# A transformer block on one core: summing the last six second-layer chunks token tile by token tile, one extra GpSimd addition, and block 1's scores in two halves

### What is the reference?

```python
def _ln(x, g, b):
    m = x.mean(-1, keepdims=True)
    v = ((x - m) ** 2).mean(-1, keepdims=True)
    return (x - m) / jnp.sqrt(v + 1e-05) * g + b

q = x @ Wq.T + pe[:, None, None, :]              # S=512, H=W=4, D=512
q5 = jnp.swapaxes(q.reshape(4, 4, 512, 8, 64), 2, 3)
k_t = jnp.swapaxes(q5, 3, 4)
bmm_qk = jnp.einsum('hwink,hwijm->hwinm', q5 * scale, k_t)
qk = softmax(bmm_qk, axis=-1)
qk = jnp.einsum('hwink,hwijm->hwinm', qk, k_t)
attn_weights = softmax(qk, axis=-1)
out = jnp.einsum('hwijk,hwikn->hwijn', attn_weights, q5)
attn_out = out.reshape(512, 4, 4, 512) @ Wfc.T
o1 = _ln(x + attn_out, g1, be1)
ffn = relu(o1 @ W1.T + b1) @ W2.T + b2           # W1: 2048x512, W2: 512x2048
return _ln(o1 + ffn, g2, be2)
```

### What was edited?

In the last block, the hidden values of chunks 10 to 15 are kept in the free x buffers; `ffn1` runs on through chunk 15, and then all 18 matmuls of token tile 0 follow, then those of tile 1, and so on. VectorE's last layer norm goes through a tile's whole work before the next tile's. GpSimd has an addition that nobody reads, behind block 1's maximum. In the prologue ScalarE copies four `wrB` rows ahead of the first weight split and takes one pass of squares ahead of the copies of `oT`; TensorE computes block 1's scores in two halves around the transposes of block 0's normed rows.

```diff
@@ shared tiles
+        spare = sb("spare", [P, NT])
+        NTAIL = 6
+        hhi_tail = xb[:, 0].rearrange("p t f -> p (t f)").bitcast(f16).rearrange("p (k n) -> p k n", n=TB)
+        hlo_tail = xb[:, 1].rearrange("p t f -> p (t f)").bitcast(f16).rearrange("p (k n) -> p k n", n=TB)
@@ gpsimd
             inv_std(0, mv_ready, 0)
             token_max(1)
+            pool.tensor_scalar(spare[:, :], half[:, 1], EPS, None, ALU.add)
             inv_std(0, mv_ready, 1)
@@ scalar
+            def hidden_kept(g, j):
+                k = j - (NJ - NTAIL)
+                act.wait_ge(ffn1_done, g + 1)
+                if k == 0:
+                    act.wait_ge(y_ready, NT * NB)
+                act.activation(hhi_tail[:, k], hps[j % 2][:, :], ACT.Relu,
+                               bias=b1S[:, j:j + 1], scale=c1).then_inc(hhi_ready, 1)
+                act.wait_ge(hlo_ready, g - 1)
+                act.activation(hf[:, j % 2], hps[j % 2][:, :], ACT.Relu,
                                bias=b1S[:, j:j + 1], scale=c1).then_inc(hf_ready, 1)
...
             act.activation(wfcS[:, :], acc[3][:, :], ACT.Copy).then_inc(wfcS_ready, 1)
+            for h in range(4):
+                copy_wr(h)
             act.wait_ge(r0_done, 1)
             act.wait_ge(scales_ready, 1)
             high_w1(0)
-            for h in range(4):
-                copy_wr(h)
             act.wait_ge(y_ready, NT)
...
             for h in range(4, NH):
                 copy_wr(h)
+            squares_w2(2)
             for t in range(NT):
                 act.wait_ge(zT_done, t + 1)
...
-            squares_w2(2)
             squares_w2(3)
...
-                    if front or j < NJ - 1:
+                    if front or j < NJ - NTAIL - 1:
                         hidden(NJ * b + j + 1, (j + 1) % NJ)
+                    elif j < NJ - 1:
+                        hidden_kept(NJ * b + j + 1, j + 1)
@@ vector
+            def hidden_low_kept(g, j):
+                dve.wait_ge(hf_ready, g + 1)
+                dve.wait_ge(hhi_ready, g + 1)
+                k = j - (NJ - NTAIL)
+                dve.tensor_tensor(hlo_tail[:, k], hf[:, j % 2], hhi_tail[:, k], ALU.subtract).then_inc(hlo_ready, 1)
...
                     dve.bn_aggr(mv[:, 1, t], bn[:, 1, t]).then_inc(mv2_ready, 1)
-                for t in range(NT):
                     dve.wait_ge(mv2_ready, NT * b + t + 1)
                     dve.scalar_tensor_tensor(y2[:, t], y2[:, t], mv[:, 1, t, 0:1], g2B[:, :],
                                              ALU.subtract, ALU.mult).then_inc(z2g_ready, 1)
@@ tensor
+            scores_1(0, 2)
             for t in range(NT):
                 te.wait_ge(z_ready, t + 1)
                 for c in range(NC):
                     mm = te.transpose(acc[t][:, c * P:(c + 1) * P], yz[:, t, c * P:(c + 1) * P], ident)
                 mm.then_inc(zT_done, 1)
-            for t in range(NT):
-                for c in range(NC):
-                    k = 400 + t * NH
-                    mm = te.matmul(aux[1][:, k:k + NH], xT1_st[:, c, t * P:(t + 1) * P], wr_c[:, c],
-                                   start=(c == 0), stop=(c == NC - 1))
-            mm.then_inc(r1_done, 1)
+            scores_1(2, NT).then_inc(r1_done, 1)
...
-            def ffn2_last(g, j):
+            def ffn2_by_token_tile(b):
                 for t in range(NT):
                     tok = slice(t * P, (t + 1) * P)
+                    for k in range(NTAIL):
+                        j = NJ - NTAIL + k
+                        if t == 0:
+                            te.wait_ge(hhi_ready, NJ * b + j + 1)
+                            te.wait_ge(hlo_ready, NJ * b + j + 1)
+                        te.matmul(acc[t][:, :], hhi_tail[:, k, tok], w2[:, j // 4, 0, j % 4], start=False, stop=False)
+                        te.matmul(acc[t][:, :], hhi_tail[:, k, tok], w2[:, j // 4, 1, j % 4], start=False, stop=False)
+                        mm = te.matmul(acc[t][:, :], hlo_tail[:, k, tok], w2[:, j // 4, 0, j % 4],
+                                       start=False, stop=(k == NTAIL - 1))
+                    mm.then_inc(last_acc_done, 1)
...
-                    if not front and j == NJ - 1:
-                        ffn2_last(NJ * b + j, j)
-                    else:
+                    if front or j < NJ - NTAIL:
                         ffn2(NJ * b + j, j, b)
+                    elif j == NJ - 1:
+                        ffn2_by_token_tile(b)
```

More of the change, by code:

```diff
@@ L343, in hidden @@
                                bias=b1S[:, j:j + 1], scale=c1).then_inc(hf_ready, 1)
+            def hidden_kept(g, j):
[7 more added lines that the diff above has]
+                act.activation(hf[:, j % 2], hps[j % 2][:, :], ACT.Relu,
+                               bias=b1S[:, j:j + 1], scale=c1).then_inc(hf_ready, 1)
             def evacuate_xT(cs):
@@ L746, in block_steps @@
                         add_ffn(b, slot)
-                    if front or j < NJ - 1:
+                    if front or j < NJ - NTAIL - 1:
                         hidden_low(NJ * b + j + 1, (j + 1) % 2)
+                    elif j < NJ - 1:
+                        hidden_low_kept(NJ * b + j + 1, j + 1)
                     if first:
@@ L964, in add_squares, with scores_1 @@
                 mm.then_inc(done, 1)
+            def scores_1(lo, hi):
+                for t in range(lo, hi):
+                    for c in range(NC):
+                        k = 400 + t * NH
+                        mm = te.matmul(aux[1][:, k:k + NH], xT1_st[:, c, t * P:(t + 1) * P], wr_c[:, c],
+                                       start=(c == 0), stop=(c == NC - 1))
+                return mm
             te.wait_ge(rmx_ready, 1)
@@ L1022, in _ @@
             ffn1_first()
-            def ffn2_last(g, j):
-                s = j % 2
-                te.wait_ge(hhi_ready, g + 1)
-                te.wait_ge(hlo_ready, g + 1)
+            def ffn2_by_token_tile(b):
                 for t in range(NT):
                     tok = slice(t * P, (t + 1) * P)
-                    te.matmul(acc[t][:, :], hhi[:, s, tok], w2[:, j // 4, 0, j % 4], start=False, stop=False)
-                    te.matmul(acc[t][:, :], hhi[:, s, tok], w2[:, j // 4, 1, j % 4], start=False, stop=False)
-                    te.matmul(acc[t][:, :], hlo[:, s, tok], w2[:, j // 4, 0, j % 4], start=False, stop=True).then_inc(last_acc_done, 1)
+                    for k in range(NTAIL):
[8 more added lines that the diff above has]
+                    mm.then_inc(last_acc_done, 1)
             def block_steps(b, slot, front):
```

### What did one profiled run look like?

The page is one execution under the profiler, slowest core; times in us unless marked ns, Lnnn a source line. Parts: engine busy times, 40 slices in busy tenths (PEclk is TensorE's granted clock), DMA queues, the critical chain, the costliest instruction groups (busy, mean ns, idle before and its releaser), DMA issues.

```text
span 1438.1 us, 21095 instructions
## 1 busy us (share of the span) xinstructions
PE 1411.5 (98%) x7879; PEld 673.3 (47%) x7879; DVE 1009.8 (70%) x2178; ACT 476.4 (33%) x622; POOL 67.9 (5%) x92
## 2 busy tenths in 40 slices
PE   6999999999999999999999999999999999999996
PEld 6544444444444444444444444444444444444442
DVE  6787786777777676786777777686786777754424
ACT  6643333233332323333233232323333233233321
POOL 0000000000000000000000000000000000000001
PEclk9999999999999999999999999999999999999998
DMA  9302010120201102020110201102020110100100
GB/s 352 110 1 62 30 46 18 62 30 30 62 1 62 30 30 62 31 47 16 62 30 30 62 2 62 30 36 56 30 59 4 62 30 30 30 1 30 30 30 30
DMA packets 76809, 65.35 MB, mean 45 GB/s; under 512 B 64160, under 2 KB 65952, under 8 KB 72736
## 3 DMA queue, kind: packets, MB, share of 16 engines
q1 hardware_dynamic: 76272, 63.71, 15.1%
q10 hardware_dynamic: 432, 0.27, 0.1%
HBM read 31.47 MB, written 16.78 MB: 34 GB/s over the span
## 4 chain that ended last, share of the span: by engine, by line
PE 96%; DVE 2%; issue 1%; ACT 0%; DMA 0%; POOL 0%; DVEq 0%; POOLq 0%; ACTq 0%
PE hps L892 45%; PE acc L921 15%; PE acc L916 15%; PE acc L917 15%; PE aux L834 1%; PE aux L865 1%; PE aux L855 1%; DMA masks_sb<-in_masks 0%; PE hps L955 0%; PE aux L949 0%; PE acc L942 0%; PE aux L1017 0%; PE aux L839 0%; DVE y L804 0%; DVE bn L795 0%
## 5 line engine op out<-in xcount | busy, mean ns | idle before, releaser
L892 PE MATMUL hps<-oT,w1hi 128*128 128x512 f16 x2040 | 607.9, 380 | 0.0
L338 ACT ACTIVATE hhi<-hps,b1S,cc 128x512 f16<-128x512 f32 x256 | 198.8, 777 | 880.4 <-PE hps L892 880.4
L590 DVE TENSOR_TENSOR hlo<-hf,hhi 128x512 f16<-128x512 f32 x256 | 177.0, 692 | 337.6 <-ACT hf L342 337.2
L892 PE MATMUL hps<-oT,w1lo 128*128 128x512 f16 x1020 | 387.1, 380 | 0.0
L917 PE MATMUL acc<-w,hhi 128*128 128x512 f16 x1016 | 385.0, 379 | 0.0
L916 PE MATMUL acc<-w,hhi 128*128 128x512 f16 x1016 | 384.9, 379 | 0.0
L892 PEld LDWEIGHTS hps<-oT,w1hi 128*128 128x128 f16 x2040 | 200.0, 98 | 241.7 <-issue 1.9
L461 DVE SCALAR_TENSOR_TENSOR scr<-xb,wrB 128x512 f32<-128x512 f32 x448 | 286.7, 687 | 0.0
L921 PE MATMUL acc<-w,hlo 128*128 128x512 f16 x1016 | 261.0, 379 | 2.2 <-DVE hlo L590 2.2
L342 ACT ACTIVATE hf<-hps,b1S,cc 128x512 f32<-128x512 f32 x256 | 196.8, 769 | 0.0
L921 PEld LDWEIGHTS acc<-w,hlo 128*128 128x128 f16 x1016 | 99.2, 98 | 122.4 <-DVE hlo L590 3.0
(11 more groups left out here) (161 smaller groups left out, 749.9 us busy)
## 6 DMA issues: line engine op xcount, KB each, us to landing
xb<-in_x SPq DMA_DIRECT2D x16, 1024.0 KB, 5.3
out_y<-y SPq DMA_DIRECT2D x15, 1024.0 KB, 3.9
w<-in_w1T SPq DMA_DIRECT2D x4, 1024.0 KB, 14.8
y<-in_w2T SPq DMA_DIRECT2D x2, 1024.0 KB, 9.3
o1b<-in_w2T SPq DMA_DIRECT2D x2, 1024.0 KB, 15.8
peb<-in_pe_parts SPq DMA_DIRECT2D x48, 32.0 KB, 4.5
w1lo<-in_wqT SPq DMA_DIRECT2D x1, 1024.0 KB, 8.3
w1lo<-in_wfc SPq DMA_DIRECT2D x1, 1024.0 KB, 11.0
```

Of the source, the lines that this page charges most:

```text
L338: act.activation(hhi[:, s], hps[s][:, :], ACT.Relu, bias=b1S[:, j:j + 1], scale=c1).then_inc(hhi_ready, 1)
L590: dve.tensor_tensor(hlo[:, s], hf[:, s], hhi[:, s], ALU.subtract).then_inc(hlo_ready, 1)
L892: mm = te.matmul(hps[s][:, :].rearrange("p (t k) -> p t k", t=NT), w[:, c, cols_], oT[:, slot, o, :, c], start=(k == 0), stop=(k == 3 * NC ...
```

### How long did it take before?

| what | value |
| --- | --- |
| measured time | 1444.4 us (1441.61 to 1445.76, 3 runs) |
| profiled execution | 1439.87 us, span 1438.1 us |
| TensorE busy | 1411.5 us (98%) |
| VectorE / ScalarE / GpSimd busy | 1009.8 / 476.4 / 67.9 us |
| one chunk on TensorE in the last block (24 matmuls) | 5.18 us (1411.14 to 1416.32), 0.216 us for each matmul |
| last block, one token tile, VectorE | L792 0.72 us, L795 0.69, L797 0.18, L800 0.75, L804 0.75 |
| last block, one token tile, GpSimd | L298 0.22 us, L300 0.57; done 1.17 us after L797 starts |
| granted TensorE clock, share of full speed | 1.00 from 110 to 127 us, 0.50 from 128 to 130, 0.75 from 130 to 132, 1.00 from 132 on |
| granted clock, prologue | 1.00 from 40 to 45 us, 0.61 from 45 to 48 |

### What was expected?

TensorE, busy 98% of the span, was taken to bound everything but the two ends and one place in block 0; 7.0 + 3.9 + 1.0 = 11.9 us less gave 1432.5 us, between 1429.5 and 1436.0.

### What happened to the run time?

The kernel now needs 0.75% less time.

The changed kernel took 1431.01 us (1429.09 to 1432.51, five runs) against 1441.61 us (1438.77 to 1445.76, five runs) before: ratio 0.9925, 95% interval 0.9904 to 0.9945. The medians differ by 10.6 us. The three runs of the kernel before that the forecast started from had a median of 1444.4 us; two more brought it to 1441.61. The two profiled executions have spans of 1430.4 and 1438.1 us and differ by 7.7 us.

What follows compares the result with a forecast made beforehand.

Steps and rivals of the forecast that it cites:

- End: Last block: tiles 3.9 us apart leave only tile 3's work behind the last matmul, 5.4 us instead of 12.5; gain 7.0 us.
- GpSimd's root: Last tile's layer norm: 1.3 us for the root, within 3.5 us left behind the last matmul.
- Block 0: Behind the maximum: the unread addition removes TensorE's 2.15 us wait and 1.7 us of halved clock; gain about 3.9 us.
- a one-time switch of GpSimd's code: Block 0: the 7 us before GpSimd's first plain operation behind the maximum, moved to when nobody waits.
- Prologue: `wrB` copies come first, ScalarE's next copies start 0.8 us earlier and that passes down the chain; counted 1.0 us.
- a chance to spare a fall of the clock: Prologue: gain up to 1.3 us if the halved scores also spare the clock's fall to 0.61.
- The slower case: Start of the tail: a TensorE wait halves the clock, 72 matmuls cost 15.6 us more, 1448 us; slower has chance 0.01.

### Why was the prediction right, and where it missed?

The forecast was 1432.5 us, 11.9 us less, from three terms: 7.0 us at the end, 3.9 in block 0, 1.0 in the prologue. The medians fell by 10.6 us to 1431.01. The main cause is the end of the last block: the time from the start of the last matmul to VectorE's end went from 11.06 to 4.62 us. The last block's change alone took the kernel from 1440.8 to 1433.68 us. That 1432.5 came so near is in part luck: the kernel before was taken at 1444.4 us, 2.8 more than its median of five runs, and the gain at 1.3 more than it was, and the two errors partly cancel.

- **End, 7.0 us forecast, 6.44 found.** The step was that tiles 3.9 us apart let three layer norms run under matmuls and leave one tile's work, and that TensorE doesn't wait ahead of the tail. It held. The spacing needs VectorE to finish each tile in its gap: with the tiles apart but VectorE in its two old loops it took 8.16 us from the last matmul to the end. One loop with the tiles at their old distance was not run. The term was mis-sized in two places. The larger one is GpSimd's root, put at 1.3 us behind the statistics, after a tile of the kernel before where VectorE was adding out of PSUM at the time. Now it comes beside VectorE's centring pass (which subtracts the mean), the addition in it takes 0.78 us instead of 0.22, and VectorE's last pass starts 1.73 us after the aggregation (1425.47 to 1427.20). With the centring moved behind the root the addition was back at 0.22 us, so the centring pass is what held it up. The Trainium skill's page "SBUF — State Buffer" says under "SBUF: two separate sides" that a VectorE operation with two SBUF inputs and a GpSimd operation that reads SBUF exclude each other for a whole instruction; the trace agrees, since the centring pass reads `y2` and `g2B` from SBUF and the addition ends 0.09 us behind it (1426.52 against 1426.43), while VectorE's addition out of PSUM, which left GpSimd at 0.22 us, reads only `o1b` as a tensor from there. The trace of the kernel before already had both cases, in its tiles 1 and 3:

```profile
1426.34 0.72 DVE L792 SCALAR_TENSOR_TENSOR y<-acc,cc,o1b 128x512 f32<-128x512 f32 x1
1426.51 0.22 POOL L298 TENSOR_SCALAR var_eps<-mv 128x1 f32<-128x1 f32 x1 [0.68 <-DVE mv L797]
...
1429.50 0.72 DVE L800 SCALAR_TENSOR_TENSOR y<-y,mv,g2B 128x512 f32<-128x512 f32 x1
1429.67 0.63 POOL L298 TENSOR_SCALAR var_eps<-mv 128x1 f32<-128x1 f32 x1 [0.71 <-DVE mv L797]
```

- **A second, smaller miss there.** The forecast had each tile's chain on VectorE shorter than the gap to the next tile. With its wait for GpSimd the chain is 3.92 us, a little longer than the 3.88 us of 18 matmuls, so that the last tile starts 0.1 us late.
- **Block 0, 3.9 us forecast, 4.0 found.** The step was that GpSimd's first plain operation behind block 1's maximum starts 7 us late, that VectorE and then TensorE wait for it, and that half clock follows TensorE's 2.15 us wait. With the unread addition alone the stretch from the first `ffn2` matmuls with low weights to the last matmul went from 1371.35 to 1367.35 us, and the kernel took 1437.14 us against 1440.8. Counting the half clock behind the wait fitted the profiled run of the kernel before. It isn't due in every run: in one trace with the wait (1.90 us there, with only the prologue changed) the clock stayed full, and the cost was 2.75 us instead of 4.0. What decides this is open; a wait of 2.61 us in the prologue of the kernel before was followed by the full clock.
- **What the pause is.** The prediction called the 7 us a one-time switch of GpSimd's code. It comes each time: in every trace the next plain operation behind each of the 15 maxima waits, 6.63 to 7.88 us where it follows directly. Behind block 1's maximum alone VectorE and TensorE have a use for the root so early that they wait. That the pause belongs to the operation following the maximum is shown; that it is a load or a switch of code is not. The Trainium skill's page "GPSIMD Engine Reference" puts, under "2.1 Instruction dispatch", about 6 us on the first call into a freshly loaded kernel, with no instruction visible; the idle time in these traces is somewhat longer, and no run here shows that it has this cause.
- **Prologue, 1.0 us forecast, 0.2 found.** The step that failed is that the 0.8 us by which ScalarE's copies start earlier pass down the chain. Counted from the first spread of the score rows, the copies of the transposed x did start 0.8 us earlier, and so did the second spread (6.59 us instead of 7.39). The gain ends at the transposes of block 0's normed rows. VectorE finishes these rows at 11.27 us with or without the change, and half of block 1's scores now stands ahead of their transposes. These therefore began at 11.2 us instead of 10.2, the low parts of `oT` came 1.0 us later, and TensorE waited 0.55 us for them in front of `ffn1`. With the scores in one piece, behind the transposes, the transposes started at 9.43 us but then waited for VectorE's rows and took 2.55 us instead of 1.96, so that `ffn1` began only 0.2 us earlier than before. At the same full clock the stretch from the first spread to the first `ffn2` matmuls with low weights took 22.81 us with the scores in one piece, 23.17 with the halves and 23.32 with the old prologue. With the whole prologue change alone the kernel took 1441.47 us, ratio 0.9991 (0.9977 to 1.0005). The halves were also given a chance to spare a fall of the clock. It fell to 0.50 at 49 us in the changed kernel all the same. Over the eight traces it fell in two of the four with the halves and in two of the four without.
- **The slower case.** A wait of TensorE ahead of the tail that would leave 72 matmuls at half clock didn't come: the granted clock is 1.00 from 1400 to 1424 us.

The misses, 0.6 at the end and 0.8 in the prologue, less 0.1 gained in block 0, leave 10.6 to 10.7 us, and the medians differ by 10.6. So close an agreement is chance, since the 95% interval of the ratio reaches from 8 to 14 us. That the two profiled spans differ by only 7.7 us is not the change's doing: in the changed kernel's profiled run the clock was lower from 16 to 30 us (0.56 of full speed against 0.79), in instructions of TensorE that are the same, and everything behind started 2.98 us later.

### What carries over to other kernels?

Where a chain per tile follows the last matmuls, hold back enough of the sum that the tiles finish as far apart as one tile's chain is long, and finish each tile in its gap; the distance without the second brought 2.9 of 6.44 us here. Price another engine's step in that chain with what will run beside it, not with what ran beside it before. An engine that pauses behind a change of its kind of work can be made to pause early, by an operation that nobody reads, if a trace shows that it is idle there and that somebody waits for it later. Before an engine is made to start earlier, follow every input of the later steps: one that does not move takes the gain away. Where a prologue's clock scatters by 3 us, compare traces between equal instructions, not by their spans.

### What did the runs show of the hardware that was not expected?

- The start of the first spread of the score rows, behind the same instructions of TensorE, lay between 29.29 and 32.27 us in eight traces; the granted clock from 16 to 30 us was 0.79 in the earliest and 0.56 in the latest. This alone scatters the times by 3 us.
- A TensorE wait of 2.15 us in block 0 was followed by half clock until 131 us in one trace, one of 1.90 us at the same place by full clock in another, and one of 2.61 us in the prologue by full clock.
- In the changed kernel GpSimd stood idle for 6.84 to 7.83 us between each of the 15 maxima over partitions and the plain operation behind it.
- A GpSimd addition on 128x1 values took 0.22 us alone and 0.78 us beside a VectorE pass with both tensors in SBUF.
